# One Trainium2 core, cross-attention and a mixture of experts: ScalarE's order around the maxima, the token turn ahead of the values, and the expert tiles written out (71 in place of 72)

## Chip, core and metric

The kernel runs on one core of a Trainium2 chip. The metric is the device time of one launch in microseconds (us). The engines are PE (TensorE; PEld are its weight loads), ACT (ScalarE), DVE (VectorE), POOL (GpSimd) and SP (SyncE, which here only issues transfers).

## What is computed

For 32 batches of 128 tokens with 256 features, one transformer block in float32. First a cross-attention with 16 heads of 16 features, then a router that picks two of eight experts for each token, each expert being a gated network of width 512. Cut to what matters:

```python
x = x + attention(layernorm(x), ctx, ctx, tau, delta, Wq, bq, Wk, bk, Wv, bv, Wo, bo)
#   scores = (q k^T) * tau + delta;  a = softmax(0.25 * scores);  out = (a v) Wo^T + bo
x = x + ffn(layernorm(x), router_w, w_gate, w_up, w_down)
#   logits = xt @ router_w.T;  topk_vals, topk_idx = top_k(logits, 2)
#   g = sigmoid(topk_vals);  g = g / g.sum()
#   for e in range(8):
#       ge = sum(where(topk_idx == e, g, 0))
#       h = silu(xt @ w_gate[e]) * (xt @ w_up[e])
#       out = out + ge[:, None] * (h @ w_down[e])
```

Most matrix products split each float32 operand in a high part (rounded to the matmul's format) and a low part (the rest), and take three products: high by high, high by low, low by high (`SPLIT`). So an operand is "turned" (transposed) on PE, its high part is copied out of the accumulators by ACT, its low part is what DVE subtracts, and only then can the product start.

## The kernel before

Each engine has its own program, written out by hand in one order; semaphores (`wait_ge`, `then_inc`) are the only tie between the engines, and an engine never passes an instruction that waits.

**Attention.** `attention_blocks` calls `step(it, loc)` on every engine for 128 steps, four to a batch, all of them written out. A unit (`ul`) is two batches, eight steps (`s = loc % 8`); two units, 16 steps (`w = loc % 16`), are called a pair here, since one expert's weights are split in each pair. In an even step PE does `scores`: products for the maxima of phase m, and for phase m-1 the scores that are exponentiated; these end with eight small products (L1256) that bring in the negated maxima, which PE turned at the end of the odd step before (L1409, `NM`) and which ACT then copied to `NMT` (L1090, "the copy of the maxima"; its semaphore is `max_ready`). Then PE does `values` for phase m-2 (L1271), and ACT the exponential (L1110, the probabilities). Every fourth step turns the attention's output ON (L1341, copied by ACT at L1120, low part by DVE at L894, and projected by PE at L1319). In step s = 0 of a unit PE turns the next unit's tokens XN (L1294; ACT's high part at L1126, DVE's low part at L937, which frees bank 5, semaphore `pj_free`), in s = 1 its context CTX into the same bank, and in s = 3, 5, 7 it makes the queries, keys and values (L1301, L1308). That order of step 0 and 1 is called the turn below.

**Beside it.** ACT normalises the tokens of two units on (L1154, two instructions) in step 3, and from w = 9 to 14 makes one piece of the high part of an expert's weights in each step (L1189, six pieces), as the last thing of the step. It waits for the raw weights, which SP loads in steps 2, 3 and 4. POOL makes the low pieces (L779) from w = 10 to 15, the scales of both layer norms (L714 to L719, L750 to L756), two copies for each batch (L740), the sum with the bias (L774), and scatters the routed rows to memory (L731, eight in a pair).

**Experts.** Behind a table (DVE) of which tile belongs to which expert, `tile_blocks` runs `NT` = 72 tiles of 128 routed rows: turn (L481), gate and up products (L494), turn of h (L509), down product (L520), and POOL's scatter with addition into the output (L370). Weights lie in a ring of three experts that SP refills. The tile's place in the ring is loaded into registers (`ring_at`, `column_at`). The eight tiles of a block are written out; blocks -1, 0, 1 and the last two are written out as well, and the six blocks from 2 to 7 are a loop:

```python
            for it in (-1, 0, 1):
                for loc in range(TPI):
                    step(it, loc)
            with eng.Fori(2, NT // TPI - 1) as it:
                for loc in range(TPI):
                    step(it, loc)
```

8192 routed rows in eight lots, each rounded up to whole tiles, fill at most 71 tiles; what is left of `NT` is computed on rows that no token owns.

Of the kernel before, what the change touches and what calls it, by code (L numbers as in the profile page):

```python
# [14 lines left out]
P = 128  # L15
# [51 lines left out]
def build(nc, x, ctx_in, tau, delta, Wq, bq, Wk, bk, Wv, bv, Wo, bo, router, w_gate, w_up, w_down, out):  # L67
# [8 lines left out]
    with ExitStack() as stack:  # L76
# [119 lines left out]
        upto_i = sb("upto_i", [1, NE], I32)  # L196
        lap_i = sb("lap_i", [1, NT], I32)
        lap_f = sb("lap_f", [1, NT])
# [115 lines left out]
        def experts_sync(sp):  # L314
# [24 lines left out]
            for i in range(TPI):  # L339
                sp.wait_ge(y_out[i], 16 * NT // TPI)  # L340

        def experts_pool(pool):
            def step(it, loc):
# [11 lines left out]
                if inside(it, TPI, t, NT):  # L355
# [3 lines left out]
                    if isinstance(it, int) and it * TPI + t == 0:  # L359
                        pool.wait_ge(x1_stored, 16 * NU)  # L360
                        pool.wait_ge(table_step, TABLE)
                    elif isinstance(it, int) and it * TPI + t <= TPI:
                        pool.wait_ge(y_out[(t - 1) % TPI], it * 16 + 16 * ((t - 1) // TPI + 1))
                    else:

                        others = pool.value_load(others_i[0:1, bass.ds(it * TPI + t - 1, 1)], min_val=16,
                                                 max_val=16 * NT // TPI)
                        pool.wait_ge(y_out[(t - 1) % TPI], others)
# [79 lines left out]
        def experts_tensor(pe):  # L448
# [9 lines left out]

            def column_at(it, t):

                if not inside(it, TPI, t, NT):
                    return None
                return pe.value_load(te_i[0:1, bass.ds(it * TPI + t, 1)], min_val=0, max_val=(SLOTS - 1) * 2 * EW),

            held = {}

            def step(it, loc):
                if loc == 0:
                    held[-2] = column_at(it, -2)
                    if inside(it, TPI, 0, NT):  # L470
                        held[0] = ring_at(it, 0)
                    else:
                        held[-1] = column_at(it, -1)

# [10 lines left out]
                if inside(it, TPI, t, NT):  # L485
                    w0, loaded = held[loc]
                    pe.wait_ge(weights_in, loaded)
# [25 lines left out]
                if inside(it, TPI, t, NT):  # L513
                    w0 = held[t][0]
                    pe.wait_ge(ht_ready, it * TPI + t + 1)
# [50 lines left out]
        def at_start(it, loc, want):  # L566
            return it == -1 and loc == want

        def phase_at(m):
# [107 lines left out]
        def _(pool):  # L677
            def const(ins):
                ins.then_inc(pool_const, 1)
# [18 lines left out]
            def values_and_laps():  # L698
                const(pool.memset(V[:, :, :, :, :], 0.0))
                pool.wait_ge(pool_const, 14)  # L700
                const(pool.memset(V[:, :, :, :, E:E + 1], 1.0))
                const(pool.iota(lap_i[:, :], [[16, NT // TPI], [0, TPI]], base=0, channel_multiplier=0))

# [82 lines left out]
        def _(dve):  # L786
# [38 lines left out]
            def step(it, loc):  # L825
# [62 lines left out]

                if j == 0:
                    bl = (loc - 8) // G  # L890
                    if inside(it, BPI, bl, NB):
                        dve.wait_ge(ont_high, it * BPI + bl + 1)
                        high, low = (t[:, :, :].rearrange("p k l -> p (k l)") for t in ONT)
                        dve.tensor_tensor(low, bank(7)[:, 0:KC * P], high.bitcast(F32), ALU.subtract  # L894
                                          ).then_inc(ont_ready, 1)

                if s == 0:
                    tokens_low(it, ul, 0)

                if j == 3:  # L900
# [16 lines left out]
                if s == 3 and inside(it, UPI, ul + 1, NU):  # L917
# [5 lines left out]
                    for c in range(KC):  # L923
                        for n in range(2):
# [5 lines left out]
                                op0=ALU.add, op1=ALU.mult)  # L930
                    ins.then_inc(pj_free, 1)

            def tokens_low(it, ul, n):
# [118 lines left out]
            dve.wait_ge(pool_const, 16)  # L1052
            dve.tensor_copy(lap_f[:, :], lap_i[:, :]).then_inc(table_step, 1)
            dve.tensor_tensor(changes[:, 0:NT - 1], te_f[:, 1:NT], te_f[:, 0:NT - 1], ALU.is_gt).then_inc(table_step, 1)
# [6 lines left out]
        def _(act):  # L1061
# [12 lines left out]
            def step(it, loc):  # L1074
# [25 lines left out]

                if loc % 2 == 0:
                    m = loc // 2
                    if inside(it, PPI, m - 1, NPH):
                        act.wait_ge(s2_done, 2 * (it * PPI + m))
                        if it * PPI + m == 1:
                            act.wait_ge(wt_ready, 6)
                        if inside(it, PPI, m - 3, NPH):
                            act.wait_ge(av_done, it * PPI + m - 2)
                        pass_waits(act)
                        act.activation(AT[:, (m - 1) % 2, :, :].rearrange("p r t -> p (r t)"),  # L1110
                                       PS[:, 2:4, :].rearrange("p r t -> p (r t)"), ACT.Exp, scale=SCALE,
                                       bias=delta_col[:, bass.ds(it * BPI + (m - 1) // 2, 1)]).then_inc(probs_ready, 1)

                if j == 0:
                    bl = (loc - 8) // G
                    if inside(it, BPI, bl, NB):
                        act.wait_ge(ot2_done, it * BPI + bl + 1)
                        if inside(it, BPI, bl - 1, NB):
                            act.wait_ge(wo_done, it * BPI + bl)
                        act.activation(ONT[0][:, :, :].rearrange("p k l -> p (k l)"), bank(7)[:, 0:KC * P], ACT.Copy  # L1120
                                       ).then_inc(ont_high, 1)

                if s in (0, 1) and inside(it, UPI, ul + 1, NU):
                    act.wait_ge(pj_filled, it * UPI * FILLS + FILLS * (ul + 1) + FILL[s] + 1)
                    dst = (XNT, CT)[s]
                    act.activation(dst[0][:, :, :].rearrange("p k t -> p (k t)"), fill_bank(it, ul, s), ACT.Copy  # L1126
                                   ).then_inc(tokens_high, 1)

# [17 lines left out]

                if s == 3 and inside(it, UPI, ul + 2, NU):
                    act.wait_ge(ln1_rstd, it * UPI * 3 + 3 * (ul + 3))
                    if inside(it, UPI, ul, NU):
                        act.wait_ge(pj_filled, it * UPI * FILLS + FILLS * ul + 1)  # L1150
                    pass_waits(act)
                    base = it * (UPI * UB * D) + UB * (ul + 2) * D
                    for b in range(UB):
                        act.activation(XN[:, ul % 2, b, :], X1[:, bass.ds(base + b * D, D)], ACT.Identity,  # L1154
                                       scale=ln_rstd[:, b:b + 1], bias=ln_shift[:, b:b + 1]).then_inc(xn_ready, 1)

# [25 lines left out]

                if 9 <= w < 15 and inside(it, 2, loc // 16, NE):
                    i, n = w - 9, loc // 16
                    if i == 0:
                        act.wait_ge(raw_in, (it * 2 + n) * 48 + 48)
                        if inside(it, 2, n - 1, NE):
                            act.wait_ge(split_out, (it * 2 + n) * 32)
                    act.activation(split_chunk(0, i), w_raw[:, i * CHW:(i + 1) * CHW], ACT.Copy).then_inc(high_ready, 1)  # L1189

            attention_blocks(act, step)
# [3 lines left out]
        def _(pe):  # L1195
# [127 lines left out]
            def step(it, loc):  # L1323
# [40 lines left out]

                if s == 1:
                    project(it, loc)
# [10 lines left out]

                if s in FILL and inside(it, UPI, ul + 1, NU) and not at_start(it, loc, SPI - 1):
                    fill(it, ul, s)

                if s == 5:
# [60 lines left out]
```

## Time and profile before

| | us |
|---|---|
| median of 3 runs | 752.73 |
| lowest, highest | 752.26, 753.38 |
| the profiled execution | 753.47 |
| its span, first to last instruction | 751.8 |
| PE busy in it | 682.7 (91%) |
| DVE, POOL, ACT busy | 402.0, 349.9, 333.9 |

The profiled execution has 1.7 us outside its span. Its rows give for each instruction the start, the duration, and in square brackets how long its engine had been idle and who ended that. "Idle" is counted from the modelled end of the instruction before; for PE a step is therefore better read from start to start.

### The profile page before, as it was taken

The page shows a single profiled execution, that of the slowest core. Times are in us where ns is not written, and L with a number is a line of the kernel's source. Part 1 is how long each engine was busy: PE and PEld are TensorE (multiplying, and loading weights), DVE is VectorE, ACT ScalarE, POOL GpSimd, SP SyncE. Part 2 cuts the span into 40 slices and gives each one's busy share as a digit, 9 for nine tenths or more (in the row PEclk, how much of TensorE's full clock was granted, in tenths as well). Part 3 has the DMA queues.
Part 4 walks back from the last instruction along what each step waited for, and adds up shares of the span by engine and source line. Part 5 has one row for each costly group of instructions (what it writes and reads, how often), then busy time and mean ns, then how long its engine had stood idle before and what let it go on. Part 6 is the DMA issues. An engine that isn't in the chain of part 4 may idle for free.

```text
span 751.8 us, 20701 instructions
## 1 busy us (share of the span) xinstructions
PE 682.7 (91%) x6795; PEld 593.0 (79%) x6796; DVE 402.0 (53%) x962; ACT 333.9 (44%) x648; POOL 349.9 (47%) x533
## 2 busy tenths in 40 slices
PE   5999999999999999985079999999999999999994
PEld 4888888888888888864068888888888888888883
DVE  4566686767777777753524444434443444444441
ACT  3466776766676766563032322322232233223320
POOL 3244558576675757566502334243333333333333
PEclk9999999999999999998579999999999999999998
DMA  5307265463718181713676364734536463233320
GB/s 174 118 20 264 71 222 174 177 220 123 259 65 325 37 309 46 271 68 87 154 238 197 57 211 65 215 52 93 181 50 213 86 190 49 46 54 56 51 30 3
DMA packets 54284, 100.02 MB, mean 133 GB/s; under 512 B 7352, under 2 KB 44480, under 8 KB 50624
## 3 DMA queue, kind: packets, MB, share of 16 engines
q1 hardware_dynamic: 28944, 71.29, 26.7%
q0 software_dynamic: 13440, 16.86, 13.3%
q10 hardware_dynamic: 11824, 10.86, 5.4%
q8 instruction: 48, 0.79, 0.4%
q14 instruction: 28, 0.23, 0.1%
HBM read 53.79 MB, written 46.24 MB: 133 GB/s over the span
## 4 chain that ended last, share of the span: by engine, by line
PE 82%; issue 5%; ACT 5%; DVE 3%; POOL 2%; DMA 2%; SPq 1%; ACTq 1%; POOLq 0%; DVEq 0%
PE PS L494 27%; PE PS L520 13%; PE PS L1301 5%; PE PS L1237 5%; PE PS L509 4%; PE PS L1271 4%; PE PS L1243 3%; PE PS L1308 3%; PE PS L1256 3%; PE PS L481 2%; PE PS L1294 2%; PE PS L1319 2%; PE PS L1391 1%; PE PS L1348 1%; DVE W L937 1%
## 5 line engine op out<-in xcount | busy, mean ns | idle before, releaser
L370 POOL DMA_INDIRECT out_dram<-V,META x72 | 111.6, 1550 | 239.5 <-issue 126.6
L494 PE MATMUL PS<-W,XST_high 128*128 x576 | 187.5, 407 | 0.0
L428 DVE TENSOR_TENSOR w_raw<-PS,w_raw 128x512 f32<-128x512 f32 x72 | 49.8, 692 | 187.3 <-ACT w_raw L403 187.3
L403 ACT ACTIVATE w_raw<-PS 128x512 f32<-128x512 f32 x72 | 43.0, 597 | 173.9 <-PE PS L494 173.9
L494 PEld LDWEIGHTS PS<-W,XST_high 128*128 128x128 f32 x576 | 103.8, 190 | 20.1
L494 PE MATMUL PS<-W,XST_low 128*128 x288 | 114.1, 396 | 0.0
L520 PE MATMUL PS<-W,HST_high 128*128 x576 | 111.6, 291 | 0.8 <-DVE V L443 0.8
L1110 ACT ACTIVATE AT<-PS,delta_col 128x1024 f32<-128x1024 f32 x64 | 71.4, 1116 | 55.2 <-PE PS L1256 54.3
L520 PEld LDWEIGHTS PS<-W,HST_high 128*128 128x128 f32 x576 | 88.2, 189 | 1.2 <-issue 1.0
L885 DVE TENSOR_REDUCE NM<-PS 128x8 f32<-128x1024 f32 x64 | 78.1, 1220 | 8.7 <-PE PS L1249 6.8
L520 PE MATMUL PS<-W,HST_low 128*128 x288 | 81.2, 282 | 0.0
L731 POOL DMA_INDIRECT routed_rows<-XP,slot x64 | 64.1, 1002 | 32.7 <-issue 18.7
L1243 PE MATMUL PS<-Kt,QB 32*128 32x128 f32 x1024 | 74.2, 283 | 0.2 <-issue 0.2
L1237 PE MATMUL PS<-QB,Kt 32*128 32x256 f32 x512 | 72.5, 400 | 0.0
L396 ACT ACTIVATE XST_high<-PS 128x256 fp32r<-128x256 f32 x72 | 27.8, 386 | 95.2 <-PE PS L481 92.5
L779 POOL TENSOR_TENSOR W<-w_raw,W 128x512 fp32r<-128x512 f32 x48 | 61.3, 1281 | 13.7 <-ACT W L1189 13.7
L494 PEld LDWEIGHTS PS<-W,XST_low 128*128 128x128 f32 x288 | 54.4, 189 | 12.7
L1243 PEld LDWEIGHTS PS<-Kt,QB 32*128 32x128 f32 x1024 | 62.1, 186 | 0.3 <-issue 0.3
L1301 PE MATMUL PS<-W 128*128 128x256 f32 x384 | 55.7, 297 | 1.3 <-DVE W L937 1.3
L351 POOL COPY META<-XP 128x2 int32<-128x2 int32 x72 | 53.0, 736 | 7.8 <-DMA XP<-routed_rows 7.8
L520 PEld LDWEIGHTS PS<-W,HST_low 128*128 128x128 f32 x288 | 54.2, 188 | 0.0
L1301 PEld LDWEIGHTS PS<-W 128*128 128x128 f32 x384 | 49.6, 197 | 4.8 <-DVE W L937 3.0
(169 smaller groups left out, 1278.1 us busy)
## 6 DMA issues: line engine op xcount, KB each, us to landing
split_weights<-W SPq DMA_DIRECT2D x14, 1536.0 KB, 7.3
W<-split_weights SPq DMA_DIRECT2D x14, 1536.0 KB, 8.7
XP<-routed_rows ACTq DMA_DIRECT2D x72, 129.0 KB, 2.5
X<-in_x_dram SPq DMA_DIRECT2D x16, 256.0 KB, 3.4
w_raw<-in_L_ffn_w_gate_dram SPq DMA_DIRECT2D x8, 512.0 KB, 9.5
w_raw<-in_L_ffn_w_up_dram SPq DMA_DIRECT2D x8, 512.0 KB, 10.5
w_raw<-in_L_ffn_w_down_dram SPq DMA_DIRECT2D x8, 512.0 KB, 8.6
out_dram<-X SPq DMA_DIRECT2D x16, 256.0 KB
```

The costliest lines, as they stand in the source:

```text
L351: pool.tensor_copy(META[:, t % TPI, :].bitcast(I32), XS[:, t % TPI, D:PW].bitcast(I32)).then_inc(meta_ready, 1)
L370: pool.indirect_dma_start(out_by_token, bass.IndirectOffsetOnAxis(ap=META[:, t % TPI, 1:2].bitcast(U32), axis=0), YS[:, t % TPI, :], None, ...
L428: dve.tensor_tensor(HS[:, t % 2, :], bank(2 * (t % 2) + 1), SG[:, t % 2, :], ALU.mult).then_inc(h_ready, 1)
L494: ins = pe.matmul(bank(2 * (t % 2) + n), XST[a][:, t % 2, k * P:(k + 1) * P], W[:, bass.ds(w0 + (b * EW + (2 * k + n) * F), F)], start=(k ...
L520: ins = pe.matmul(bank(6)[:, 0:D], HST[a][:, t % 2, c * P:(c + 1) * P], W[:, bass.ds(w0 + (b * EW + GUW + c * D), D)], start=(c == 0 and i ...
L731: pool.indirect_dma_start(routed[:, :], bass.IndirectOffsetOnAxis(ap=slot[:, gl % 2, i, k:k + 1].bitcast(U32), axis=0), XP[:, bl % RING, k ...
L779: pool.tensor_tensor(split_chunk(1, i), w_raw[:, i * CHW:(i + 1) * CHW], split_chunk(0, i).bitcast(F32), ALU.subtract).then_inc(low_ready, 1)
L885: dve.tensor_reduce(NM[:, 2 * h:2 * h + 2, 0:G], PS[:, 0:2, :].rearrange("p r (g s) -> p r g s", g=G), AX.X, ALU.max, negate=True).then_in ...
L1110: act.activation(AT[:, (m - 1) % 2, :, :].rearrange("p r t -> p (r t)"), PS[:, 2:4, :].rearrange("p r t -> p (r t)"), ACT.Exp, scale=SCALE ...
L1237: pe.matmul(bank(2 + r)[:, 2 * c * P:2 * (c + 1) * P].rearrange("p (n l) -> p n l", n=2), Kt[group(m - 1, r), ou, c, ot], QB[group(m - 1, ...
L1243: pe.matmul(bank(r)[:, (2 * c + n) * P:(2 * c + n + 1) * P], QB[group(m, r), nu, c, n, nt], Kt[group(m, r), nu, c, nt], start=(c == 0 and ...
L1301: ins = pe.matmul(to[:, c * UT:(c + 1) * UT], wt[a][:, k, c * P:(c + 1) * P], src[b][:, k, :], start=(k == 0 and i == 0), stop=(k == KC - ...
```

## The change

ScalarE: the expert pieces go from one in each of six steps (w = 9 to 14) to two, w = 8 and 10 and 14 ahead of the exponential (`HIGH_AHEAD`), w = 10, 12 and 14 at the step's end (`HIGH_BEHIND`), none in an odd step; the normalisation goes from the end of step 3 to step 4, ahead of its exponential. The turn: where `turns_ahead` holds (14 of the units' first steps), PE turns the tokens before `values` and the context before `project`; ACT rounds the tokens and the contexts before the exponential; DVE takes the tokens' low part before the contexts'. Experts: `NT` = 71, all blocks are written out, the register `held` for a tile's weights is kept till its down product, and the constants follow. The diff, without the constants' last uses and the bodies that are only moved into functions:

```diff
+HIGH_AHEAD = {8: 0, 10: 1, 14: 4}
+HIGH_BEHIND = {10: 2, 12: 3, 14: 5}
...
-NT = 2 * TOK // P + NE
+NT = 2 * TOK // P + NE - 1
...
         def tile_blocks(eng, step):
 
-            for it in (-1, 0, 1):
-                for loc in range(TPI):
-                    step(it, loc)
-            with eng.Fori(2, NT // TPI - 1) as it:
-                for loc in range(TPI):
-                    step(it, loc)
-            for it in (NT // TPI - 1, NT // TPI):
+            for it in range(-1, NT // TPI + 2):
                 for loc in range(TPI):
                     step(it, loc)
...
             def step(it, loc):
-                if loc == 0:
-                    held[-2] = column_at(it, -2)
-                    if inside(it, TPI, 0, NT):
-                        held[0] = ring_at(it, 0)
-                    else:
-                        held[-1] = column_at(it, -1)
+                if it == 0 and loc == 0:
+                    held[0] = ring_at(it, 0)
...
-                    if loc == 0:
-                        held[-1] = column_at(it, -1)
-                    if loc + 1 < TPI:
-                        held[loc + 1] = ring_at(it, t + 1)
+                    if inside(it, TPI, t + 1, NT):
+                        held[it * TPI + t + 1] = ring_at(it, t + 1)
...
+        def turns_ahead(it, loc):
+
+            return loc % 8 == 0 and it >= 0 and it * SPI + loc > 0 and inside(it, UPI, loc // 8 + 1, NU)
...
+                if turns_ahead(it, loc):
                     tokens_low(it, ul, 0)
+                    contexts_low(it, loc)
+                else:
+                    contexts_low(it, loc)
+                    if s == 0:
+                        tokens_low(it, ul, 0)
...
+                if w in HIGH_AHEAD:
+                    expert_high(it, loc, HIGH_AHEAD[w])
+
+                if s == 4 and it >= 0:
+                    norm_tokens(it, ul)
+
+                if turns_ahead(it, loc):
+                    tokens_rounded(it, ul, s)
+                    contexts_rounded(it, loc)
+                    probabilities(it, loc)
+                else:
+                    probabilities(it, loc)
+                    contexts_rounded(it, loc)
+                    if s in (0, 1):
+                        tokens_rounded(it, ul, s)
...
+                if s == 3 and it < 0:
+                    norm_tokens(it, ul)
...
-                if 9 <= w < 15 and inside(it, 2, loc // 16, NE):
-                    i, n = w - 9, loc // 16
+                if w in HIGH_BEHIND:
+                    expert_high(it, loc, HIGH_BEHIND[w])
...
                     scores(it, loc // 2)
+                    if turns_ahead(it, loc):
+                        fill(it, ul, 0)
                     if inside(it, PPI, loc // 2 - 2, NPH):
                         values(it, loc // 2 - 2)
...
-                if s == 1:
+                if s == 1 and not turns_ahead(it, loc - 1):
                     project(it, loc)
...
+                if s == 1 and turns_ahead(it, loc - 1):
+                    project(it, loc)
```

How the order moves, first on PE, in the turn at w = 0 from the last products of `scores` to the turn of the maxima (`XN` the tokens, `AT,V` the values' product, `ON` the attention's output, `X2T` and `Mb` the router's two, `W 128x256` the projection). Before:

```order
L1256 MATMUL PS<-W 128x128 x8
L1271 MATMUL PS<-AT,V 32x128 x8
L1341 MATMUL PS<-ident,ON 128x128 x2
L1348 MATMUL PS<-WrT,X2T 128x8 x2
L1361 MATMUL PS<-Mb,ones_b 128x8 x4
L1294 MATMUL PS<-ident,XN 128x128 x4
L1319 MATMUL PS<-W 128x256 x6
L1294 MATMUL PS<-ident,CTX 128x128 x4
L1409 MATMUL PS<-ident,NM 128x128
```

And now:

```order
L1273 MATMUL PS<-W 128x128 x8
L1311 MATMUL PS<-ident,XN 128x128 x4
L1288 MATMUL PS<-AT,V 32x128 x8
L1360 MATMUL PS<-ident,ON 128x128 x2
L1367 MATMUL PS<-WrT,X2T 128x8 x2
L1380 MATMUL PS<-Mb,ones_b 128x8 x4
L1311 MATMUL PS<-ident,CTX 128x128 x4
L1336 MATMUL PS<-W 128x256 x6
L1431 MATMUL PS<-ident,NM 128x128
```

The tokens' turn has gone ahead of the values, and the context's turn ahead of the projection.

Then on ACT, from the turn at w = 8 to the copy of the maxima at w = 12 (`64x128` is that copy, `X2T` the router's tokens, `AT` the exponential, `W<-PS 128x256` the contexts' high part, `W<-PS 128x512` the tokens' or the context's, `w_raw` an expert piece, `XN` the normalisation). Before:

```order
L1120 ACTIVATE W<-PS 128x256
L1126 ACTIVATE W<-PS 128x512 x2
L1189 ACTIVATE W<-w_raw 128x512
L1090 ACTIVATE W<-PS 64x128
L1110 ACTIVATE AT<-PS,delta_col 128x1024
L1135 ACTIVATE OT<-PS 128x512
L1144 ACTIVATE XP<-X,shift,rstd 128x256
L1189 ACTIVATE W<-w_raw 128x512
L1154 ACTIVATE XN<-X,ln_shift,ln_rstd 128x256 x2
L1189 ACTIVATE W<-w_raw 128x512
L1090 ACTIVATE W<-PS 64x128
```

And now:

```order
L1167 ACTIVATE W<-w_raw 128x512
L1205 ACTIVATE W<-PS 128x512
L1199 ACTIVATE W<-PS 128x256
L1189 ACTIVATE AT<-PS,delta_col 128x1024
L1205 ACTIVATE W<-PS 128x512
L1083 ACTIVATE W<-PS 64x128
L1167 ACTIVATE W<-w_raw 128x512
L1189 ACTIVATE AT<-PS,delta_col 128x1024
L1116 ACTIVATE OT<-PS 128x512
L1125 ACTIVATE XP<-X,shift,rstd 128x256
L1167 ACTIVATE W<-w_raw 128x512
L1083 ACTIVATE W<-PS 64x128
```

One piece now stands ahead of the tokens' rounding, and neither a piece nor the normalisation stands any more between `XP` and the next copy of the maxima but the one at the end of w = 10.

## Rows read from the trace of the kernel before

**Rows 1.** The page: the span.

```profile
span 751.8 us, 20701 instructions
```

**Rows 2.** Waits of PE, 20 to 338 us: total, times, longest.

```profile
PE PS L1319 <- DVE W L894: 4.3, 10, 0.8
PE PS L1294 <- DVE W L937: 3.8, 9, 1.4
```

**Rows 3.** Timeline of PE: nine turns of the maxima, w = 1 to w = 1.

```profile
104.66 0.27 PE L1409 MATMUL PS<-ident,NM 128*128 128x128 f32 x1
109.09 0.27 PE L1409 MATMUL PS<-ident,NM 128*128 128x128 f32 x1
114.19 0.27 PE L1409 MATMUL PS<-ident,NM 128*128 128x128 f32 x1
118.60 0.27 PE L1409 MATMUL PS<-ident,NM 128*128 128x128 f32 x1
124.02 0.27 PE L1409 MATMUL PS<-ident,NM 128*128 128x128 f32 x1
129.00 0.27 PE L1409 MATMUL PS<-ident,NM 128*128 128x128 f32 x1
135.08 0.27 PE L1409 MATMUL PS<-ident,NM 128*128 128x128 f32 x1
139.57 0.27 PE L1409 MATMUL PS<-ident,NM 128*128 128x128 f32 x1
145.19 0.27 PE L1409 MATMUL PS<-ident,NM 128*128 128x128 f32 x1
```

**Rows 4.** Timeline of the turn at w = 0, PE, ACT and DVE.

```profile
141.23 0.65 PE L1271 MATMUL PS<-AT,V 128*32 128x128 f32 x16
...
142.65 0.63 PE L1294 MATMUL PS<-ident,XN 128*128 128x128 f32 x4
...
143.32 0.60 ACT L1126 ACTIVATE W<-PS 128x512 fp32r<-128x512 f32 x1 [0.45 <-PE PS L1294]
143.38 0.78 PEld L1319 LDWEIGHTS PS<-W 128*128 128x128 f32 x6 [0.33 <-DVE W L894]
...
143.95 0.69 DVE L937 TENSOR_TENSOR W<-PS,W 128x512 fp32r<-128x512 f32 x1 [0.63 <-ACT W L1126]
...
144.69 0.42 PEld L1294 LDWEIGHTS PS<-ident,CTX 128*128 128x128 f32 x4 [0.54 <-DVE W L937]
```

**Rows 5.** Timeline around the copy of the maxima at w = 12.

```profile
130.72 0.27 ACT L1090 ACTIVATE W<-PS 64x128 fp32r<-64x128 f32 x1
...
131.04 0.66 PE L1256 MATMUL PS<-W 32*128 32x128 f32 x8 [0.44 <-ACT W L1090]
```

**Rows 6.** Timeline, w = 6 to w = 11: POOL's norm scales, ACT's and PE's next step.

```profile
115.98 0.24 POOL L714 TENSOR_SCALAR rstd<-mv 128x1 f32<-128x1 f32 x1 [0.58 <-DVE mv L861]
...
127.67 0.26 POOL L719 TENSOR_SCALAR shift<-mv,rstd 128x1 f32<-128x1 f32 x1 [0.21 <-POOL rstd L716]
...
128.07 0.60 ACT L1144 ACTIVATE XP<-X,shift,rstd 128x256 f32<-128x256 f32 x1
...
128.72 0.44 PE L1397 MATMUL PS<-ident,XP 128*128 128x128 f32 x2
```

**Rows 7.** SP's issue of the last raw weights, and that transfer's row on the page (time to landing).

```profile
110.79 0.39 SPq L665 DMA_DIRECT2D w_raw<-in_L_ffn_w_down_dram  x1
...
w_raw<-in_L_ffn_w_down_dram SPq DMA_DIRECT2D x8, 512.0 KB, 8.6
```

**Rows 8.** Timeline of PE: the turn of tiles 3, 16 and 67.

```profile
388.74 0.38 PE L481 MATMUL PS<-ident,XP 128*128 128x128 f32 x2
...
452.05 0.38 PE L481 MATMUL PS<-ident,XP 128*128 128x128 f32 x2
...
707.99 0.38 PE L481 MATMUL PS<-ident,XP 128*128 128x128 f32 x2
```

**Rows 9.** Waits of PE's weight loads, 380 to 752 us: total, times, longest.

```profile
PEld PS L481 <- issue: 5.7, 7, 2.0
```

More of the change, by code:

```diff
@@ L196, in build @@
         upto_i = sb("upto_i", [1, NE], I32)
-        lap_i = sb("lap_i", [1, NT], I32)
+        lap_i = sb("lap_i", [1, TPI * (NT // TPI + 1)], I32)
         lap_f = sb("lap_f", [1, NT])
@@ L485, in step @@
                 if inside(it, TPI, t, NT):
-                    w0, loaded = held[loc]
+                    w0, loaded = held[it * TPI + t]
                     pe.wait_ge(weights_in, loaded)
@@ L513, in step @@
                 if inside(it, TPI, t, NT):
-                    w0 = held[t][0]
+                    w0 = held[it * TPI + t][0]
                     pe.wait_ge(ht_ready, it * TPI + t + 1)
@@ L887, in step @@
                                           AX.X, ALU.max, negate=True).then_inc(max_found, 1)
[L889 to L897, printed above, removed]
-                    tokens_low(it, ul, 0)
+                if turns_ahead(it, loc):
+                    tokens_low(it, ul, 0)
+                    contexts_low(it, loc)
[3 more added lines that the diff above has]
+                        tokens_low(it, ul, 0)
                 if j == 3:
@@ L931, in step, with contexts_low @@
                     ins.then_inc(pj_free, 1)
+            def contexts_low(it, loc):
+                bl = (loc - 8) // G
+                if loc % G == 0 and inside(it, BPI, bl, NB):
+                    dve.wait_ge(ont_high, it * BPI + bl + 1)
+                    high, low = (t[:, :, :].rearrange("p k l -> p (k l)") for t in ONT)
+                    dve.tensor_tensor(low, bank(7)[:, 0:KC * P], high.bitcast(F32), ALU.subtract
+                                      ).then_inc(ont_ready, 1)
             def tokens_low(it, ul, n):
@@ L1099, in step @@
                                        ).then_inc(x2t_ready, 1)
[L1101 to L1127, printed above, removed]
+                if w in HIGH_AHEAD:
[11 more added lines that the diff above has]
+                        tokens_rounded(it, ul, s)
                 if j == 2:
@@ L1145, in step @@
                                        scale=rstd2[:, 0:1], bias=shift2[:, 0:1]).then_inc(xp_ready, 1)
[L1147 to L1155, printed above, removed]
+                if s == 3 and it < 0:
+                    norm_tokens(it, ul)
                 if s == 5 and inside(it, UPI, ul + 1, NU):
@@ L1181, in step, with expert_high @@
                         act.activation(ge[:, :, :], mx[:, :, 0:2], ACT.Exp, scale=-1.0).then_inc(gate_exp, 1)
-                if 9 <= w < 15 and inside(it, 2, loc // 16, NE):
-                    i, n = w - 9, loc // 16
+                if w in HIGH_BEHIND:
+                    expert_high(it, loc, HIGH_BEHIND[w])
+            def expert_high(it, loc, i):
+                n = loc // 16
+                if inside(it, 2, n, NE):
                     if i == 0:
@@ L1189, in step, with norm_tokens @@
                     act.activation(split_chunk(0, i), w_raw[:, i * CHW:(i + 1) * CHW], ACT.Copy).then_inc(high_ready, 1)
+            def norm_tokens(it, ul):
+                if inside(it, UPI, ul + 2, NU):
+                    act.wait_ge(ln1_rstd, it * UPI * 3 + 3 * (ul + 3))
+                    if inside(it, UPI, ul, NU):
+                        act.wait_ge(pj_filled, it * UPI * FILLS + FILLS * ul + 1)
+                    pass_waits(act)
+                    base = it * (UPI * UB * D) + UB * (ul + 2) * D
+                    for b in range(UB):
+                        act.activation(XN[:, ul % 2, b, :], X1[:, bass.ds(base + b * D, D)], ACT.Identity,
+                                       scale=ln_rstd[:, b:b + 1], bias=ln_shift[:, b:b + 1]).then_inc(xn_ready, 1)
@@ new lines, in probabilities @@
+            def probabilities(it, loc):
+                m = loc // 2
+                if loc % 2 == 0 and inside(it, PPI, m - 1, NPH):
+                    act.wait_ge(s2_done, 2 * (it * PPI + m))
+                    if it * PPI + m == 1:
+                        act.wait_ge(wt_ready, 6)
+                    if inside(it, PPI, m - 3, NPH):
+                        act.wait_ge(av_done, it * PPI + m - 2)
+                    pass_waits(act)
+                    act.activation(AT[:, (m - 1) % 2, :, :].rearrange("p r t -> p (r t)"),
+                                   PS[:, 2:4, :].rearrange("p r t -> p (r t)"), ACT.Exp, scale=SCALE,
+                                   bias=delta_col[:, bass.ds(it * BPI + (m - 1) // 2, 1)]).then_inc(probs_ready, 1)
@@ new lines, in contexts_rounded, with tokens_rounded @@
+            def contexts_rounded(it, loc):
+                bl = (loc - 8) // G
+                if loc % G == 0 and inside(it, BPI, bl, NB):
+                    act.wait_ge(ot2_done, it * BPI + bl + 1)
+                    if inside(it, BPI, bl - 1, NB):
+                        act.wait_ge(wo_done, it * BPI + bl)
+                    act.activation(ONT[0][:, :, :].rearrange("p k l -> p (k l)"), bank(7)[:, 0:KC * P], ACT.Copy
+                                   ).then_inc(ont_high, 1)
+            def tokens_rounded(it, ul, s):
+                if inside(it, UPI, ul + 1, NU):
+                    act.wait_ge(pj_filled, it * UPI * FILLS + FILLS * (ul + 1) + FILL[s] + 1)
+                    act.activation((XNT, CT)[s][0][:, :, :].rearrange("p k t -> p (k t)"), fill_bank(it, ul, s), ACT.Copy
+                                   ).then_inc(tokens_high, 1)
@@ L1376, in step @@
                     ins.then_inc(bias_turned, 1)
-                if s in FILL and inside(it, UPI, ul + 1, NU) and not at_start(it, loc, SPI - 1):
+                if s in FILL and inside(it, UPI, ul + 1, NU) and not at_start(it, loc, SPI - 1) and not turns_ahead(it, loc):
                     fill(it, ul, s)
+                if s == 1 and turns_ahead(it, loc - 1):
+                    project(it, loc)
                 if s == 5:
```

12 lines of the change are left out of this document (4 added, 8 removed).

## The prediction

> **What bounds the kernel now.** I read the page first. The span is 751.8 us [rows 1] and PE is busy for 91% of it, so what counts is where PE waits, and how much work it has. The span falls in two stages: attention to about 343 us, experts from 378 us on.
>
> In attention I read the waits of PE. Two names lead: the projection waits for DVE's low part of the contexts, and the turn of the context waits for DVE's low part of the tokens, which must leave bank 5 [rows 2]. These sums count only idle time from the modelled end of the matmul before, so I went on to a ruler that does not depend on it: the turn of the maxima, once in two steps, always the last work of its step. Over one pair it stands at 104.66, 109.09, 114.19, 118.60, 124.02, 129.00, 135.08, 139.57 and 145.19 [rows 3], that is steps of 4.43, 5.10, 4.41, 5.42, 4.98, 6.08, 4.49 and 5.62. The second and the sixth hold the same work for PE and differ by 0.98; the first and the fifth do too, and differ by 0.55. The two that hold a turn (5.42, 5.62) are read below. So a pair of 40.53 us has some 3.2 us of waits, far more than the page's list says.
>
> In the experts PE's tiles follow each other without a gap but at the loop's boundary. Tile 3 starts at 388.74 and tile 16 at 452.05, both in written-out blocks: 63.31 / 13 = 4.87 us for a tile. Tile 67 starts at 707.99: 255.94 us for 51 tiles, where 51 x 4.87 would be 248.4 [rows 8]. So the six passes of the loop cost 7.5 us, 1.25 each. The wait ahead of a loop's first turn has the releaser "issue", nothing but PE's own sequencer [rows 9].
>
> **The change part by part.**
>
> *One tile less.* 4.87 us [rows 8]. It is the last one, on rows that belong to nobody, and everything behind it (last down product, last scatter) shifts with it.
>
> *Loop written out.* The written-out tiles 3 to 16 cross two block boundaries, with the same register loads, at 4.87 throughout [rows 8]. So I take the whole 7.5 us. The bounds: nothing comes back if something else than the loop stands behind it, and no more than 7.5 can. I take the upper end, since the row from which it is read is the same code. The Trainium skill (Advanced Engine Details and Errata, Control Flow Timing) puts a compare-and-branch at about 108 ns and a branch at about 51 ns; an estimate from that page is six passes at 0.16, 1.0 us in place of 7.5, and a sum of 734.2 for the profiled execution. The trace does not agree: it shows 1.25 us a pass.
>
> *Copy of the maxima at w = 12.* It starts at 130.72, behind a piece, though its input is there from 129.27 (129.00 + 0.27), and PE's eight products wait until 131.04 [rows 3, 5]. In the new order neither a piece nor the normalisation stands between `XP` and this copy but one piece, which starts at about 128.6 and is 0.6 long. So the copy can start at 129.3 and the step shrinks to its sister's 5.10: 0.98 gained, in seven pairs (the last has no turn). The normalisation (two instructions, 1.1 us) now stands ahead of the exponential of steps 4 and 12 and delays that by 0.2 to 0.4 us; what waits for it is the contexts' copy and with it the projection of step 5, which has a fill of 1.5 us ahead of it on PE. I cost that at nothing; without that cover it would be 14 x 0.3 = 4 us.
>
> *Copy at w = 10.* Here too a piece and a copy stood ahead; the fifth step would shrink from 4.98 to the first's 4.43, but part of it is not ScalarE's, so 0.45.
>
> *The turn at w = 0.* The two waits are 0.33 and 0.54 [rows 4], 0.87 together. Now: the tokens' turn takes the place of the values at 141.23. From the start of that turn ACT's copy follows after 0.67 (142.65 to 143.32), DVE after another 0.63 (143.95) and is done 0.69 later, so bank 5 is free at 141.23 + 0.67 + 0.63 + 0.69 + 0.05 = 143.27. PE gets there, with all its other work in between, at 142.65 + 0.50 = 143.15 (0.50 is the length of four turns). The wait left is 0.12. The contexts' low part is due about when the context's turn is done, 143.7, so the projection does not wait. Gain 0.87 - 0.12 = 0.75. The exponential slips by 1.8 us to end near 144.3; the next scores need it at 144.6. That is thin, and a rival below.
>
> *The turn at w = 8.* The same waits, in a step shorter by 0.20 for the ranking products that it lacks (5.62 - 5.42, rows 3). So PE reaches bank 5 0.20 sooner, 0.32 of waiting is left, and the gain is 0.55.
>
> *Who is late next: POOL.* From w = 6 to w = 10 POOL works without a pause (four scatters, two copies, the bias, both norms' scales): it starts at 115.98 after an idle time of 0.58 for DVE's statistics, which hang on step w = 5, and its last scale starts at 127.67 and ends at 127.93. ACT normalises at 128.07 for 0.60, and PE's turn of that tile starts at 128.72, 0.05 later [rows 6]. PE arrives at just this time today. None of POOL's work gets shorter, so from w = 5 (114.19) to w = 11 (129.00) the 14.81 us [rows 3] stand, and the 0.55 and 0.45 are eaten there. That holds for the five pairs with scatters and turns; the first two have no scatters yet.
>
> *A piece ahead of the turn at w = 8.* It waits for the last raw weights: issued at 110.79, landed 8.6 later at 119.4 [rows 7]. ACT is ready for it about 1.0 after the maxima's turn, at 119.6. That is a margin of 0.2, with another 0.7 before the tokens' copy needs ACT. Since the turn at w = 0 gets shorter and the weights' bytes don't, up to 0.75 of that can go. Where it does, the delay falls in the slack that POOL leaves. Nothing.
>
> *Sum.* Pairs with scatters: 5 x (0.98 + 0.75) = 8.65. The first two pairs: at most 2 x (0.98 + 0.75 + 0.55 + 0.45) = 5.5, of which I take 4.7, as the first pair has no ranking yet and less to win. Attention 13.3, loop 7.5, tile 4.9: 25.7. From the profiled execution's 753.5 that is 727.8; it stands 0.7 above the median of the runs (752.73), so the forecast for the median is **727.0**.
>
> **The rivals.**
>
> 1. POOL does not bind: its work could overlap otherwise when PE comes sooner. Then all seven pairs gain the 1.0 more, 5 x 1.0 = 5.0: 722. For it: PE waits only 0.05 for POOL today. Against it: the chain from w = 5 has no gap but the first.
> 2. The turn gives nothing: the late exponential or the late weights hold ACT in each of the 14 turns, so the next scores start late by what was won. Then 7 x 0.75 + 2 x 0.55 = 6.3 less: 733. For it: margins of 0.3 and 0.2. Half of it is as likely as all of it: 730.
> 3. The loop's 7.5 are not the loop's, but registers or loads that stay, and nothing of them comes back: 734.5. Against it: tiles 3 to 16.
> 4. Slower: the written-out program is not fed fast enough. 48 tiles that were a loop are now straight code on five engines. It decides against the change from 25.7 / 48 = 0.54 us a tile, and at 0.6 the time would be 756. Against it: tiles 3 to 16 are straight code already, on all five engines, and so are attention's 128 steps.
> 5. The change does not do what it says. The order of the engines shows that it does, so only its worth is open.
>
> **How the numbers follow.** What I worked out, within 2 us: 0.50. Rival 1: 0.15. Rival 2 in whole or in half: 0.20. Rival 3: 0.08. Rival 4: 0.02, and several of them together (2 and 3: 741) 0.05. The range reaches from rival 1 (722, so 721.5 with its own spread) to rivals 2 and 3 (733 and 734.5): 721.5 to 734.5. Runs of this kernel agree within 0.15%, so a difference of over 0.2% (1.5 us) can be told from none. Faster by more than that in all cases but the fourth: 0.97; the same 0.01; slower 0.02.
>
> **What the profile will show.** Experts: tiles 4.87 apart from the third to the last, no wait for issue, 71 turns. Attention: steps of the maxima's turn of 5.1 at w = 11 to 13, 4.9 at w = 15 to 1, and from w = 5 to w = 11 14.8 as before in the later pairs, with PE now idle ahead of the turn of XP (L1397 before), released by ACT and behind it POOL; in the first two pairs no such wait. If that wait is missing and the steps are shorter, rival 1. If PE waits at the scores for the exponential, or ACT at a piece for a transfer, rival 2. It would be wrong altogether if tiles are no longer evenly spaced, or if a wait that I costed at nothing (the projection of step 5) shows up in each unit.

## The result, and the profile after

| | before | changed |
|---|---|---|
| median (us), 4 runs each | 753.06 | 728.03 |
| lowest, highest | 752.26, 754.09 | 727.51, 730.49 |
| profiled execution, its span | 753.47, 751.8 | 727.51, 725.8 |

The ratio is 0.9673, with a 95% interval of 0.9648 to 0.9699: 25 us faster, where 26 were forecast (727.0; 721.5 to 734.5).

The page of the changed kernel, its span and the engines' busy time:

```profile
span 725.8 us, 20112 instructions
PE 665.3 (92%) x6765; PEld 585.4 (81%) x6765; DVE 398.1 (55%) x958; ACT 331.6 (46%) x644; POOL 348.0 (48%) x530
```

PE's busy time fell by 17 us, yet its program lacks only one tile (30 of 6795 recorded matmuls, 4.9 us). In attention, from the first turn of the maxima to the last, the same 4439 matmuls count as busy for 298.7 us before and for 290.0 us now: the ends of matmuls are modelled, and part of a wait stands in the rows as work. So nearly all of the 26 us but the tile was waiting. The same ruler as [rows 3], the turns of the maxima of the same pair, w = 1 to w = 1 (timeline of PE):

```profile
99.30 0.27 PE L1431 MATMUL PS<-ident,NM 128*128 128x128 f32 x1
103.71 0.27 PE L1431 MATMUL PS<-ident,NM 128*128 128x128 f32 x1
108.81 0.27 PE L1431 MATMUL PS<-ident,NM 128*128 128x128 f32 x1
113.22 0.27 PE L1431 MATMUL PS<-ident,NM 128*128 128x128 f32 x1
118.23 0.27 PE L1431 MATMUL PS<-ident,NM 128*128 128x128 f32 x1
123.64 0.27 PE L1431 MATMUL PS<-ident,NM 128*128 128x128 f32 x1
128.75 0.27 PE L1431 MATMUL PS<-ident,NM 128*128 128x128 f32 x1
133.18 0.27 PE L1431 MATMUL PS<-ident,NM 128*128 128x128 f32 x1
138.18 0.27 PE L1431 MATMUL PS<-ident,NM 128*128 128x128 f32 x1
```

The steps are 4.41, 5.10, 4.41, 5.01, 5.41, 5.11, 4.43 and 5.00. Against before the sixth lost 0.97, the last 0.62, the fourth 0.41 - and the fifth, from w = 9 to w = 11, gained 0.43. From w = 5 to w = 11 it is 123.64 - 108.81 = 14.83, and it was 14.81 [rows 3]. Who holds PE there stands in the timeline that answers to [rows 6]:

```profile
110.60 0.24 POOL L702 TENSOR_SCALAR rstd<-mv 128x1 f32<-128x1 f32 x1 [0.62 <-DVE mv L849]
...
122.30 0.26 POOL L707 TENSOR_SCALAR shift<-mv,rstd 128x1 f32<-128x1 f32 x1 [0.21 <-POOL rstd L704]
122.72 0.60 ACT L1125 ACTIVATE XP<-X,shift,rstd 128x256 f32<-128x256 f32 x1 [0.98 <-POOL shift L707]
123.37 0.20 PEld L1419 LDWEIGHTS PS<-ident,XP 128*128 128x128 f32 x2 [1.00 <-ACT XP L1125]
```

POOL needs from the first row to the second 11.70 us; before it was 11.69. ACT now idles for it, and PE for ACT. The waits of PE in attention (18 to 330 us) show it as a name that [rows 2] did not have:

```profile
PE PS L1311 <- DVE W L930: 2.9, 5, 1.4
PE PS L1419 <- ACT XP L1125: 2.7, 4, 0.8
PE PS L1413 <- ACT OT L1116: 2.5, 2, 1.3
PE PS L1336 <- DVE W L923: 2.1, 3, 0.8
```

The wait for the copy of the maxima is gone from the list. Before, it stood there as the third name (waits of PE, 20 to 338 us):

```profile
PE PS L1256 <- ACT W L1090: 2.8, 7, 0.4
```

In the experts, the turns of tiles 3, 16 and 70, the last (they answer to [rows 8]; tiles are counted from 0):

```profile
375.65 0.38 PE L467 MATMUL PS<-ident,XP 128*128 128x128 f32 x2
...
438.94 0.38 PE L467 MATMUL PS<-ident,XP 128*128 128x128 f32 x2
...
701.82 0.38 PE L467 MATMUL PS<-ident,XP 128*128 128x128 f32 x2
```

63.29 / 13 = 4.868 and 262.88 / 54 = 4.868: one pitch (distance from tile to tile) from tile 3 to the last. The waits for issue inside the loop are gone, that of [rows 9] and a second one, at the turn of h, which the same list had before (waits of PE's weight loads, 380 to 752 us):

```profile
PEld PS L509 <- issue: 4.9, 9, 0.7
```

Where the 26.0 us of the two spans (751.8 to 725.8) went, each from the first and last row of its stretch: attention from its first turn of the maxima to its last 312.2 to 299.4, 12.8; tiles from tile 3 to the last 338.7 to 326.2, 12.6; all the rest, start, table, first three tiles and tail, 0.6. That rest is not the change's: over the profiled executions of all kernels below the first turn of the maxima stands anywhere from 25.9 to 27.8 us, and the first three tiles take 10.1 to 11.7.

### The profile page after: what moved, and what is told of

It is laid out like the page before. It is cut to its first block, busy times and chain, and to the rows that moved or that the text cites. A ratio compares the mean times of both kernels' runs of the same rounds, so it can differ in the third digit from the quotient of the medians.

```text
span 725.8 us, 20112 instructions
## 1 busy us (share of the span) xinstructions
PE 665.3 (92%) x6765; PEld 585.4 (81%) x6765; DVE 398.1 (55%) x958; ACT 331.6 (46%) x644; POOL 348.0 (48%) x530
## 4 chain that ended last, share of the span: by engine, by line
PE 81%; POOL 6%; issue 4%; DVE 3%; DMA 2%; ACT 1%; SPq 1%; POOLq 1%; ACTq 1%; DVEq 0%
PE PS L480 27%; PE PS L504 13%; PE PS L1318 6%; PE PS L1254 5%; PE PS L493 4%; PE PS L1288 3%; PE PS L1260 3%; PE PS L1325 3%; PE PS L1336 3%; POOL routed_rows L719 2%; PE PS L467 2%; PE PS L1273 2%; PE PS L1413 2%; PE PS L1311 2%; PE PS L1367 1%
## 5 line engine op out<-in xcount | busy, mean ns | idle before, releaser
L366 POOL DMA_INDIRECT out_dram<-V,META x71 | 110.1, 1550 | 229.2 <-issue 94.0
L480 PE MATMUL PS<-W,XST_high 128*128 x568 | 185.2, 407 | 0.0
L504 PE MATMUL PS<-W,HST_high 128*128 x568 | 109.9, 291 | 0.8 <-DVE V L439 0.8
```

Of the source, the lines that this page charges most:

```text
L366: pool.indirect_dma_start(out_by_token, bass.IndirectOffsetOnAxis(ap=META[:, t % TPI, 1:2].bitcast(U32), axis=0), YS[:, t % TPI, :], None, ...
L480: ins = pe.matmul(bank(2 * (t % 2) + n), XST[a][:, t % 2, k * P:(k + 1) * P], W[:, bass.ds(w0 + (b * EW + (2 * k + n) * F), F)], start=(k ...
L504: ins = pe.matmul(bank(6)[:, 0:D], HST[a][:, t % 2, c * P:(c + 1) * P], W[:, bass.ds(w0 + (b * EW + GUW + c * D), D)], start=(c == 0 and i ...
```

## The experiments

Numbers of stretches below are from the profiled execution of each kernel, the ratios from its timed runs against the kernel before, run beside it. The kernel before read 753.1 to 754.9 us in these groups of runs, so a time is good to 1 or 2 us against one of another group, and the stretches decide where less is at stake.

**The token turn undone.**

```diff
-            return loc % 8 == 0 and it >= 0 and it * SPI + loc > 0 and inside(it, UPI, loc // 8 + 1, NU)
+            return False
```

> The changed kernel with its token turn undone (PE, ACT and DVE in the old order in steps 0 and 1), all else as changed. My theory: the turn at w = 0 is worth 0.62 us in each of 7 pairs (step of the maxima's turn 5.00 back to 5.62), the one at w = 8 only in the first two pairs (5.01 back to 5.42), since in the five later ones POOL sets w = 5 to w = 11. So 4.8 us more than the changed kernel, about 733, and w = 5 to w = 11 stays at 14.8 with a smaller wait of PE for ACT's XP. Rival (POOL doesn't bind, the turn counts 14 times): 7.2 us more, 735, and w = 5 to w = 11 gets longer by 0.4.

732.43 us, ratio 0.9712 (0.9694 to 0.9729). Attention took 303.9, 4.5 more than in the changed kernel. In all pairs but the first the step w = 15 to w = 1 went back to 5.62 (5.41 in the first) and w = 7 to w = 9 to 5.41, and yet w = 5 to w = 11 stayed at 14.8 in the five pairs with scatters. PE's turns of the maxima at w = 5, 7, 9 and 11:

```profile
111.29 0.27 PE L1431 MATMUL PS<-ident,NM 128*128 128x128 f32 x1
115.71 0.27 PE L1431 MATMUL PS<-ident,NM 128*128 128x128 f32 x1
121.12 0.27 PE L1431 MATMUL PS<-ident,NM 128*128 128x128 f32 x1
126.11 0.27 PE L1431 MATMUL PS<-ident,NM 128*128 128x128 f32 x1
```

14.82: 0.4 more in the turn, 0.4 less of waiting behind it. So the turn pays at w = 0 in seven pairs and at w = 8 in the second alone (0.4; in the first there is 0.05 to win): eight times of fourteen.

**ScalarE's order undone.**

```diff
-                if w in HIGH_AHEAD:
-                    expert_high(it, loc, HIGH_AHEAD[w])
-
-                if s == 4 and it >= 0:
-                    norm_tokens(it, ul)
...
-                if s == 3 and it < 0:
+                if s == 3:
                     norm_tokens(it, ul)
...
-                if w in HIGH_BEHIND:
-                    expert_high(it, loc, HIGH_BEHIND[w])
+                if 9 <= w < 15:
+                    expert_high(it, loc, w - 9)
```

> The changed kernel with ScalarE's pieces and normalisation back in their old places (one piece in each of w = 9 to 14, normalisation in step 3). My theory: the step from w = 11 to w = 13 goes from 5.10 back to about 6.1 in 7 pairs (6.9 us), the one from w = 9 to w = 11 back to 4.9 in the first two pairs only (0.9), in all 7.8 more than the changed kernel, about 736. Rival (the copy of the maxima matters only by its listed wait): 7 x 0.44 = 3.1 us more, 731.

734.73 us, ratio 0.9765 (0.9732 to 0.9798). Attention 306.3, 6.9 more. The waits of PE have the copy of the maxima again:

```profile
PE PS L1267 <- ACT W L1083: 2.8, 7, 0.4
```

The list says 7 waits of 2.8 us together; the step from w = 11 to w = 13 says 5.97 to 6.09 in place of 5.10, 6.6 us together. The ruler is right and the list is short, as attention's 6.9 and the time of the whole show. One part of my expectation failed: w = 9 to w = 11 stayed at 4.43 and 4.41 in the first two pairs, where I had put 0.9 us. It did so with the turn undone as well. So either of the two edits alone brings the copy at w = 10 forward. That it was late because a piece and a late copy of the context both stood ahead of it is my reading of the order; which of the two counts how much was not tried.

**The loop back, 71 tiles.** Five passes (blocks 2 to 6), with the registers handled as before.

```diff
-            for it in range(-1, NT // TPI + 2):
+            for it in (-1, 0, 1):
+                for loc in range(TPI):
+                    step(it, loc)
+            with eng.Fori(2, NT // TPI - 1) as it:
+                for loc in range(TPI):
+                    step(it, loc)
+            for it in range(NT // TPI - 1, NT // TPI + 2):
                 for loc in range(TPI):
                     step(it, loc)
```

> The changed kernel with 71 tiles and the loop back (five passes in place of six, since one block less fits in the loop). My theory: 1.25 us a pass, 6.3 more, about 734, with waits for issue at the turn of tiles 16, 24, 32, 40, 48 and none elsewhere. Rival (the loop's cost is the compare-and-branch that the Trainium skill prices, Advanced Engine Details and Errata, Control Flow Timing): under 1 us more, 729.

734.93 us, ratio 0.9749 (0.9731 to 0.9767). The tiles from tile 3 to the last took 332.63 against 326.17: 6.5 for five passes, 1.3 each. PE's weight loads waited for issue:

```profile
PEld PS L511 <- issue: 4.5, 9, 0.7
PEld PS L483 <- issue: 2.9, 5, 0.7
```

L483 is the first turn of a pass, L511 the turn of h behind its first products. From turn to turn, the step up to a pass's first turn is 0.4 to 0.7 us longer than 4.87, and the next one 0.6 to 0.7: 6.0 us in the five passes. The other 0.5 lies in four tiles outside them, three of these behind the loop. My expectation named only the first wait, and "none elsewhere" was wrong.

**72 tiles, written out.**

```diff
-NT = 2 * TOK // P + NE - 1
+NT = 2 * TOK // P + NE
```

> The changed kernel, written out, with 72 tiles. Theory: one tile's pitch, 4.87 us more, 733. Rival (the last tile's work was partly hidden behind the last scatters): under 3 us more.

735.23 us, ratio 0.9744 (0.9724 to 0.9764): 7.2 more than the changed kernel's 728.03 (of another group of runs), where one tile is 4.9. The tiles' turns show most of it (timeline of PE; 51 tiles lie between the two rows, first of this kernel, then of the changed one):

```profile
441.92 0.38 PE L467 MATMUL PS<-ident,XP 128*128 128x128 f32 x2
...
691.74 0.38 PE L467 MATMUL PS<-ident,XP 128*128 128x128 f32 x2
```

```profile
443.81 0.39 PE L467 MATMUL PS<-ident,XP 128*128 128x128 f32 x2
...
692.09 0.38 PE L467 MATMUL PS<-ident,XP 128*128 128x128 f32 x2
```

249.82 / 51 = 4.898 against 248.28 / 51 = 4.868. From tile 3 to the last it is 333.1 against 326.2, 6.9: one tile, and 2.0 us of a longer pitch. It was run again:

> The written-out kernel with 72 tiles once more. Open: its tiles stood 4.898 us apart where the changed kernel's stand 4.868, though PE's program is the same but for one tile. If that belongs to the execution, the pitch is 4.87 this time and the time 733; if it belongs to the program, it is 4.90 again and the time 735.

735.19 us, ratio 0.9743 (0.9723 to 0.9763), and the same 333.1 us. So the pitch belongs to the program. With the number of tiles one table had grown by eight words, a small one of laps, from 72 to 80 (the others have one word for each tile and grew by one). Its length was set apart from the number of tiles, both ways; the instruction that fills it follows:

```diff
# 72 tiles
-        lap_i = sb("lap_i", [1, TPI * (NT // TPI + 1)], I32)
+        lap_i = sb("lap_i", [1, NT], I32)
# the changed kernel, 71 tiles
-        lap_i = sb("lap_i", [1, TPI * (NT // TPI + 1)], I32)
+        lap_i = sb("lap_i", [1, TPI * (NT // TPI + 2)], I32)
```

> The written-out kernel with 72 tiles, and the small table of laps allocated with 72 words (nine laps) in place of 80 (ten). Everything allocated behind it, the tiles' operands among them, moves 32 bytes down in SBUF. Theory A (the pitch hangs on where the operands lie): 4.87 us a tile, 733 and about 2 less than with 80 words. Theory B (it hangs on the number of tiles, or on where in the program the tiles stand): 4.90 again, 735.

> The changed kernel (71 tiles) with the same table allocated with 80 words in place of 72, nothing else changed. Theory A: the pitch goes from 4.868 to 4.90 and the time from 728 to 730. Theory B: 4.868 and 728 as before.

72 tiles with the short table: 733.07 us, ratio 0.9718 (0.9689 to 0.9747); from tile 3 to the last 331.1, one tile (4.9) more than 326.2. 71 tiles with the long table: 731.06 us, ratio 0.9701 (0.9671 to 0.9732), 328.2, 2.0 more. Two of its tiles' turns, 51 tiles apart:

```profile
444.17 0.38 PE L467 MATMUL PS<-ident,XP 128*128 128x128 f32 x2
...
693.97 0.38 PE L467 MATMUL PS<-ident,XP 128*128 128x128 f32 x2
```

249.80 / 51 = 4.898. So the pitch of 4.868 or 4.898 follows the length of a table that the tiles never touch, and not the number of tiles. What it can change is where the tensors allocated behind it lie; those of the tiles' operands that hold the turned rows and the turned h (`XST`, `HST`) are among them, the weights `W` and attention's operands are not, and attention is 299.3 to 299.4 in all these kernels. That it is the place is therefore likely, but which tensor it is, and why, was not tried.

**POOL's sum with the bias off its chain.** The chain of w = 6 to w = 10 holds two such instructions, 1.4 us (timeline of POOL, kernel before):

```profile
123.25 1.41 POOL L774 TENSOR_TENSOR X<-X,bo_all 128x256 f32<-128x256 f32 x2
```

```diff
-                if s == 7 and it >= 0 and inside(it, UPI, ul + 2, NU):
-                    pool.wait_ge(xn_ready, it * UPI * UB + UB * (ul + 3))
-                    for b in range(UB):
-                        xb = X1[:, bass.ds((it * (UPI * UB) + UB * (ul + 2) + b) * D, D)]
-                        pool.tensor_tensor(xb, xb, bo_all[:, :], ALU.add).then_inc(x_biased, 1)
...
+                if w in (1, 12) and it * UPI + ul > 0 and inside(it, UPI, ul + 1, NU):
+                    pool.wait_ge(xn_ready, it * UPI * UB + UB * (ul + 2))
+                    for b in range(UB):
+                        xb = X1[:, bass.ds((it * (UPI * UB) + UB * (ul + 1) + b) * D, D)]
+                        pool.tensor_tensor(xb, xb, bo_all[:, :], ALU.add).then_inc(x_biased, 1)
```

> The changed kernel with POOL's sum with the bias (two instructions, 1.4 us) taken out of step 7: that of the even units goes to the end of step w = 12, that of the odd ones to the end of w = 1. So it leaves POOL's chain from w = 6 to w = 10. My theory (POOL binds there, and only since the change): from w = 5 to w = 11 14.8 us become 13.9, PE's wait ahead of the turn of XP goes, 5 pairs x 0.9 = 4.7 us less than the changed kernel, about 723.5. The split weights are also written out 1.4 us sooner, so ACT's wait for the raw weights at w = 8 shrinks. Rival (ACT's wait for the raw weights is what binds, or the wait at XP is DVE's): under 1 us less.

723.97 us, ratio 0.9619 (0.9602 to 0.9636). Attention 294.7, 4.7 less. PE's turns of the maxima from w = 5 to w = 11:

```profile
109.48 0.27 PE L1431 MATMUL PS<-ident,NM 128*128 128x128 f32 x1
113.90 0.27 PE L1431 MATMUL PS<-ident,NM 128*128 128x128 f32 x1
118.90 0.27 PE L1431 MATMUL PS<-ident,NM 128*128 128x128 f32 x1
123.31 0.27 PE L1431 MATMUL PS<-ident,NM 128*128 128x128 f32 x1
```

13.83, and 13.83 to 13.85 in all five later pairs, and PE's wait for `XP` is gone from its list. Its attention is the shortest of all versions run here. Half the dose, only the second of the two instructions moved from w = 7:

> As bias_moved, but of the two instructions of step w = 7 only the second is moved to w = 12, the first stays (the odd units' go to w = 1 as there). Theory (POOL's chain from w = 6 to w = 10 is what PE waits for, 1 us for 1 us): taking 0.7 us from it brings w = 5 to w = 11 from 14.8 to 14.1 in the five later pairs (13.8 is reached where POOL does not bind), 3.5 us less than the changed kernel, about 725. Rival (the gain of bias_moved came from the earlier split weights, which are here as early): 13.8, as in bias_moved, 724.

724.50 us, ratio 0.9608 (0.9586 to 0.9629); w = 5 to w = 11 was 14.12 to 14.14 in the five later pairs, attention 296.3. In time the two can't be told apart, but the stretch can: 0.7 us off the chain gave 0.7, and 1.4 gave the 1.0 that there was to win. The earlier split weights are in both (ACT waits for the raw weights 4.9 us in the changed kernel's attention, 0.2 with the full move and 0.3 with the half), so they are not the cause. And the full move in the kernel before the change:

> The same move of POOL's sum with the bias in the kernel before the change. My theory: POOL is at its edge there, but PE does not wait (0.05 in a pair), so nothing: within 0.7 us of the kernel before. Rival (POOL already bound before the change): 3 us less or more of it.

753.78 us, ratio 1.0004 (0.9992 to 1.0015): nothing in the time. The ruler shows a little, 14.80 to 14.70 from w = 5 to w = 11 and 6.08 to 5.98 from w = 11 to w = 13 in the five later pairs, 1 us in all of the profiled execution. So POOL held PE for next to nothing until the change took the other waits away.

**The first piece behind the turn.**

```diff
-HIGH_AHEAD = {8: 0, 10: 1, 14: 4}
-HIGH_BEHIND = {10: 2, 12: 3, 14: 5}
+HIGH_AHEAD = {10: 1, 14: 4}
+HIGH_BEHIND = {8: 0, 10: 2, 12: 3, 14: 5}
```

> The changed kernel with the first expert piece of a pair at the end of step w = 8 in place of ahead of the tokens' rounding, so that the turn no longer stands behind a wait for the raw weights. Theory (the late weights cost the turn at w = 8 up to 0.6 us in the later pairs, but POOL's slack hides it): the step from w = 7 to w = 9 is 5.0 in all pairs (5.63 and 5.27 in the sixth and seventh now), and the time stays within 0.7 us of the changed kernel. Rival (this wait costs the whole kernel): 1 to 3 us less.

727.72 us, ratio 0.9660 (0.9645 to 0.9675). In the changed kernel ACT waits for the raw weights in the five later pairs, for 0.40 to 1.54 us. The longest, in the sixth pair (timeline of ACT):

```profile
232.45 0.63 ACT L1167 ACTIVATE W<-w_raw 128x512 fp32r<-128x512 f32 x1 [1.54 <-DMA w_raw<-in_L_ffn_w_down_dram]
```

There the step from w = 7 to w = 9 is 5.63 in place of 5.01, but not for the weights alone: this step begins with a wait for issue. A profiled attention has one such wait or none (timeline of PE):

```profile
230.64 0.49 PE L1254 MATMUL PS<-QB,Kt 32*128 32x256 f32 x2 [0.45 <-issue]
```

The seventh pair has no such wait, and there the weights make the step 5.27. With the piece moved the step is 5.0 in all pairs but the sixth (5.33, again with a wait for issue, 0.26), attention is 299.25 against 299.40, and w = 5 to w = 11 is still 14.80 to 14.83. The late weights are real and cost nothing, since POOL's slack takes them. My expectation had put all of the 5.63 down to them.

**The changed kernel once more.**

> The changed kernel once more, on the chip of these runs: 728.0 +- 0.7.

728.83 us, ratio 0.9671 (0.9655 to 0.9688), attention 299.3. It ran beside the full move of the sum with the bias, with its ratio of 0.9619, which lies clear of it, and beside the first piece behind the turn, with 0.9660, which does not.

## Why the prediction was right, and where not

*What bounds.* Right. PE's waits in attention were longer than the list of waits says, and the ruler of the turns of the maxima gave their size. Undoing a part gave back what the ruler had shown and not what the list had.

*One tile less, 4.87.* Right: 4.91 between 72 and 71 tiles with the operands in the same place. With the table left to grow, 6.9; the prediction had no such term, and needed none, as both kernels that it compared have a table of 72 words.

*The loop, 7.5.* Right in size; the prediction saw only the first of its two gaps. 12.6 for loop and tile together against 12.4 forecast, and 1.3 us a pass with the loop back, against 1.25. The compare-and-branch of the Trainium skill (Advanced Engine Details and Errata, Control Flow Timing) would give an estimate of 0.8 us for five passes; the runs show 6.5. What the rest of a pass is made of, fetching or register work, was not tried.

*The copy of the maxima at w = 12, 0.98 in seven pairs.* Right: 0.87 to 0.99, 6.6 in all. The normalisation, costed at nothing, shows up nowhere.

*The copy at w = 10, 0.45 in two pairs.* The size was right (0.45 and 0.47), the cause was half of it: either of two edits brings it.

*The turn.* The mechanism was right and its size too large: 0.62 in place of 0.75 at w = 0 and 0.41 in place of 0.55 at w = 8. The term that was too small is PE's own work in the new order. In the old one the tokens' turn took 0.40 up to the projection (142.65 to 143.38, less its wait of 0.33, [rows 4]), and the gain 0.87 - 0.12 assumes that this stays. Now it takes 0.58 up to the values: their weight loads, which come behind those of a full-width turn, wait 0.17 for issue (timeline of PE's weight loads, changed kernel):

```profile
134.84 0.42 PEld L1311 LDWEIGHTS PS<-ident,XN 128*128 128x128 f32 x4
...
135.42 0.38 PEld L1288 LDWEIGHTS PS<-AT,V 128*32 128x32 f32 x16 [0.17 <-issue]
```

The wait left ahead of the context's turn is about 0.07 in place of 0.12 (0.17 us now lie between the starts of the router's last products and of that turn, 0.10 lay there before). 0.18 more and 0.05 less are the missing 0.13. Why the switch costs 0.17 was not tried.

*Attention's sum, 13.3.* It came out at 12.8, partly by luck. The named terms gave 12.1: 6.6 for w = 12, 4.1 for the turn at w = 0 where 5.25 were forecast (0.4 only in the first pair), and 1.4 for w = 8 and w = 10 in the first two pairs, where the first pair's w = 8 had next to nothing to win (5.05 to 5.02). The other 0.8 had no term: 0.4 in the steps from w = 13 to w = 15, and most of the rest in one step of the fifth pair, 5.50 before and 5.10 now, in which PE before waited for issue. The 0.6 us outside the two stretches are luck of the same kind.

*POOL late next.* Right, in all five pairs: 14.81 to 14.83 from w = 5 to w = 11. It is the step on which 5 us of the forecast hung, and rival 1 would have been at 722. It falls by three runs: the turn undone moves nothing there, the bias off the chain moves it by 1.0, the same move before the change by 0.1. One reading in it was wrong: POOL does not work "without a pause". Its rows between the two of [rows 6] have gaps of 0.2 to 0.5 us, most of them put to issue. They belong to the chain all the same, which is as long before as after, 11.7 us.

*The piece ahead of the turn.* The forecast was a margin of 0.2 us, from which up to 0.75 could go, and no cost. The wait came and the cost did not. The margin had been read in the third pair, where ACT now waits 0.40; in the four behind it the wait is 0.8 to 1.5.

*The rivals.* The second half of rival 2 (late weights) is there but hidden; no late exponential showed. Rival 3 and rival 4 fell by the even pitch of the tiles.

## What to carry to other kernels

Measure an in-order engine by a landmark that comes once in every step and compare steps that hold the same work; the list of waits gave 2.8 us for waits that cost 6.6. Before an edit that takes away waits, look for the engine whose busy stretch ends just where the first one gets to: what that engine does not give up is eaten there, and here moving two of its instructions gave 4.7 us, and in the kernel before the change nothing that its time shows. And keep the memory layout fixed when sizes are compared, or 2 us of it will be read as the effect.

## What the hardware showed that I had not expected

A pass of a loop on five engines costs 1.3 us in PE, nearly all of it in two places: ahead of its first turn and again behind the first tile's products, though the same tiles written out run without a gap. And the same matmuls stood 4.868 or 4.898 us apart a tile, in the profiled execution of each kernel, by whether a small table elsewhere in SBUF is 72 or 80 words long.
